# A selective scan whose state inputs are made for two states at a time, and whose products with C are added in pairs on GpSimd

## The edit

TensorE makes the inputs of a pair together: the diagonals of the two states are interleaved to 256 columns, so one matmul with one block of dt u as weights gives both states, step by step in turn, and each scan reads every second column. The four matmuls of a pair go to two PSUM banks, two to each; the middle bank (2) serves every pair, banks 1 and 3 alternate. GpSimd adds the two products of every pair, and TensorE adds one sum per pair. The 16 columns of B are turned from the projected rows, which ScalarE copies out of PSUM, in place of a matmul of their own. The row of C now passes through bank 0, in order with the projections, and ScalarE's copies of the projections come a step earlier.

```diff
-        self.xp, self.Crow, self.diag, self.diagD = a.ring(2, 2, 258), a.ring(4, 512), a.ring(4, 512), a.new(4, 128)
+        self.xp, self.Crow, self.diag, self.diagD = a.ring(2, 2, 258), a.ring(4, 512), a.ring(2, 4, 256), a.new(4, 128)
...
-        order = front[0] + front[1] + [(kind, h, j) for h in range(2) for kind in ("z", "out") for j in range(4)]
-        self.number, self.alone = {use: n for n, use in enumerate(order)}, len(front[0])
...
+        self.alone = len(front[0])
+        at = {0: 0, 1: 1, 2: 2, 3: 3, 7: 4, 8: 5, 9: 6, 10: 7, 11: 8, 12: 9, 13: 10, 15: 11, 16: 12, 17: 13, 18: 14}
+        order = list(front[0])
+        for n in range(self.FIRST, self.LAST):
+            if n > self.FRONT[0][1][-1]:
+                order += [front[1][at[ph]] for h, ph in self.during(self.FRONT, n) if h and ph in at]
+                order += [("z", h, ph) for h, ph in self.during(self.GATES, n) if ph < 4]
+                order += [("out", h, ph // 2) for h, ph in self.during(self.BACK, n) if ph % 2 == 0]
+            if n in self.spread_at:
+                if n > 0:
+                    order.append(("spread", *self.spread_at[n]))
+        self.number = {use: n for n, use in enumerate(order)}
...
@@ -2282,13 +2292,45 @@
     def read_item(self, eng, i):
         sig, (h, s, c) = self.sig, self.items[i]
         eng.wait_ge(sig["m scan"], i + 1)
-        eng.wait_ge(sig["m spread"], 16 * h + s + 1)
-        eng.wait_ge(sig["m total"], i - 4)
+        self.crow_made(eng, h, s)
+        if i % 2:
+            eng.wait_ge(sig["m paired"], (i - 3) // 2)
+        else:
+            eng.wait_ge(sig["m total"], i - 4)
         return eng.e.tensor_tensor(self.y[i % 5], self.st[i % 3], self.Crow[s % 4], ALU.mult)
 
     def free(self, t, u):
 
         t.wait_ge(self.sig["m kept"], u - 1 if u < self.alone else u)
...
+
+    def made(self, n):
+
+        m, j = divmod(n, 2)
+        first = 512 + 512 * (m % 2)
+        return self.g.PS[:, first:first + 1024].rearrange("p (t j) -> p j t", j=2)[:, j, :]
+
+    def crow_made(self, eng, h, s):
+
+        if ("spread", h, s) in self.number:
+            eng.wait_ge(self.sig["m kept"], self.number["spread", h, s] + 1)
+        else:
+            eng.wait_ge(self.sig["m spread"], 2 if h == 0 else 0)
+
+    def pe_inputs(self, t, m, part):
+
+        sig, (h, s, i) = self.sig, self.items[2 * m]
+        t.wait_ge(sig["m kept"], self.number["turn", h, i] + 1)
+        t.wait_ge(sig["m diagonal"], 16 * h + s + 2)
+        t.wait_ge(sig["m scan"], 2 * m if part else 2 * m - 2)
+        if part:
+            t.wait_ge(sig["m spread"], 2)
+        bank = self.ps[2 if part else 1 + 2 * (m % 2)]
+        for c in range(2):
+            b = 2 * (part ^ (m % 2)) + c
+            o = t.e.matmul(bank[:, c * 256:(c + 1) * 256], self.dtuT[h][:, i, b * 128:(b + 1) * 128],
+                           self.diag[s // 2 % 2][:, b, :], start=True, stop=True)
+        if part:
+            o.then_inc(*sig.up("m bu", 2))
...
                 elif ph == 9:
                     u = self.number["columns", h, 0]
                     self.free(t, u)
+                    t.wait_ge(sig["m kept"], self.number["rows", h, 1] + 1)
                     for b in range(4):
-                        for i in range(4):
-                            m = e.matmul(self.bank(u)[:, b * 16:(b + 1) * 16], self.xc[h][:, i, b * 128:(b + 1) * 128],
-                                         Wx[:, i, 128:144], start=i == 0, stop=i == 3)
+                        m = e.transpose(self.bank(u)[:, b * 16:(b + 1) * 16], self.tmp[4][0:16, b * 128:(b + 1) * 128],
+                                        g.C[0:16, 0:16])
                     m.then_inc(*sig.up("m made"))
...
-            if 0 <= n < self.N:
-                h, s, i = self.items[n]
-                t.wait_ge(sig["m kept"], self.number["turn", h, i] + 1)
-                t.wait_ge(sig["m diagonal"], 16 * h + s + 1)
-                t.wait_ge(sig["m scan"], n - 1)
-                for b in range(4):
-                    m = e.matmul(ps[1 + 2 * (n % 2)][:, b * 128:(b + 1) * 128],
-                                 self.dtuT[h][:, i, b * 128:(b + 1) * 128], self.diag[s % 4][:, b * 128:(b + 1) * 128],
-                                 start=True, stop=True)
-                m.then_inc(*sig.up("m bu"))
+            if 0 <= n < self.N and n % 2 == 0:
+                self.pe_inputs(t, n // 2, 0)
             if n in self.spread_at:
                 h, s = self.spread_at[n]
                 t.wait_ge(sig["m rows split"], h + 1)
                 t.wait_ge(sig["m selector"], 1)
-                t.wait_ge(sig["m spread"], 16 * h + s)
-                e.matmul(ps[2][:, :], self.sel[0:96, 16 + s:17 + s].to_broadcast([96, 128]), self.bc[h][0:96, :], start=True,
-                         stop=True).then_inc(*sig.up("m rows"))
+                if n > 0:
+                    self.free(t, self.number["spread", h, s])
+                else:
+                    t.wait_ge(sig["m spread"], s)
+                e.matmul(ps[0 if n > 0 else 2][:, :], self.sel[0:96, 16 + s:17 + s].to_broadcast([96, 128]), self.bc[h][0:96, :],
+                         start=True, stop=True).then_inc(*sig.up("m made" if n > 0 else "m rows"))
+            if 0 <= n < self.N and n % 2:
+                self.pe_inputs(t, n // 2, 1)
             if 0 <= n - 5 < self.N:
...
-                if i % 2:
-                    self.read(t, n - 4)
-                    e.matmul(ps[4 + i][:, :], g.ident, self.y[n % 5], start=False, stop=s == 15).then_inc(*sig.up("m total"))
-                elif s % 2:
-                    t.wait_ge(sig["m paired"], (n - 5) // 4 + 1)
+                if s % 2:
+                    t.wait_ge(sig["m paired"], (n - 5) // 2 + 1)
                     e.matmul(ps[4 + i][:, :], g.ident, self.y[n % 5], start=False, stop=s == 15).then_inc(*sig.up("m total", 2))
...
                 v.wait_ge(sig["m a"], i + 1)
                 v.wait_ge(sig["m bu"], i + 1)
                 self.read(v, i - 2)
-                e.tensor_tensor_scan(self.st[i % 3], self.a[i % 3], ps[1 + 2 * (i % 2)][:, :], 0.0, ALU.mult,
+                e.tensor_tensor_scan(self.st[i % 3], self.a[i % 3], self.made(i), 0.0, ALU.mult,
                                      ALU.add).then_inc(*sig.up("m scan"))
...
-        u = self.number["rows", h, 1]
-        b = self.bank(u)
-        v.wait_ge(sig["m made"], u + 1)
-        v.wait_ge(sig["m kept"], u)
-        v.step(e.tensor_copy(bc[0:96, :], b[0:96, :]).then_inc(v.own, 1))
+        v.wait_ge(sig["m kept"], self.number["rows", h, 1] + 1)
+        v.step(e.tensor_copy(bc[0:96, :], r[0:96, :]).then_inc(v.own, 1))
         for p0 in (32, 64):
             v.wait_ge(v.own, v.n)
-            v.step(e.tensor_tensor(r[p0:p0 + 32, :], b[p0:p0 + 32, :], bc[p0:p0 + 32, :], ALU.subtract).then_inc(v.own, 1))
+            v.step(e.tensor_tensor(r[p0:p0 + 32, :], r[p0:p0 + 32, :], bc[p0:p0 + 32, :], ALU.subtract).then_inc(v.own, 1))
             v.wait_ge(v.own, v.n)
-            m = e.tensor_copy(bc[p0:p0 + 32, :], r[p0:p0 + 32, :])
-            if p0 == 32:
-                v.step(m.then_inc(v.own, 1))
-            else:
-                m.then_inc(*sig.up("m kept"))
-        v.wait_ge(sig["m kept"], u + 1)
+            v.step(e.tensor_copy(bc[p0:p0 + 32, :], r[p0:p0 + 32, :]).then_inc(v.own, 1))
+        v.wait_ge(v.own, v.n)
...
+            if n - 1 in self.spread_at:
+                self.spread(a, n - 1, *self.spread_at[n - 1])
             for h, ph in self.during(self.FRONT, n):
-                if 1 <= ph < 5:
-                    i = ph - 1
+                if ph < 4:
+                    i = ph
...
-                elif ph == 8:
+                elif ph == 7:
                     u = self.number["rows", h, 0]
                     a.wait_ge(sig["m made"], u + 1)
                     a.wait_ge(sig["m kept"], u)
                     if h:
                         a.wait_ge(sig["m made"], self.number["dt", 0, 3] + 1)
                     e.activation(self.D, self.bank(u)[:, :], ACT.Copy).then_inc(*sig.up("m kept"))
-                elif ph == 10:
+                elif ph == 8:
+                    u = self.number["rows", h, 1]
+                    a.wait_ge(sig["m made"], u + 1)
+                    a.wait_ge(sig["m kept"], u)
+                    a.wait_ge(sig["m rows split"], h)
+                    e.activation(self.tmp[4][0:96, :], self.bank(u)[0:96, :], ACT.Copy).then_inc(*sig.up("m kept"))
...
+                elif ph == 9:
                     u = self.number["columns", h, 0]
...
-                if 11 <= ph < 15:
-                    i = ph - 11
+                if 10 <= ph < 14:
...
-                if 1 <= ph < 5:
-                    u = self.number["z", h, ph - 1]
+                if ph < 4:
+                    u = self.number["z", h, ph]
...
-            if n - 1 in self.spread_at:
-                h, s = self.spread_at[n - 1]
-                r = 16 * h + s
```

(43 more changed lines are left out.)

## The program it belongs to

```python
xz = x @ W_in
xp, z = jnp.split(xz, 2, axis=-1)
xc = lax.conv_general_dilated(jnp.transpose(xp, (0, 2, 1)), conv_w, (1,), [(1, 1)], feature_group_count=d, ...)
xc = jax.nn.silu(jnp.transpose(xc + conv_b[None, :, None], (0, 2, 1)))
x_dbl = xc @ W_x
dt_in, Bm, Cm = x_dbl[..., :R], x_dbl[..., R:R + S], x_dbl[..., R + S:]
dt = jax.nn.softplus(dt_in @ W_dt + b_dt)
A = -jnp.exp(A_log)

def step(h, ins):
    u_t, dt_t, B_t, C_t = ins
    dA = jnp.exp(dt_t[:, :, None] * A)
    h = dA * h + dt_t[:, :, None] * B_t[:, None, :] * u_t[:, :, None]
    y_t = jnp.einsum('bds,bs->bd', h, C_t)
    return (h, y_t)
_, yT = lax.scan(step, h0, xsT)
y = jnp.swapaxes(yT, 0, 1) + xc * D
return (y * jax.nn.silu(z)) @ W_out
```

## Where the time went without the edit

| | value |
|---|---|
| median of 3 runs (2355.11 to 2363.13) | 2360.46 us |
| span of the profiled execution | 2361.9 us |
| TensorE, VectorE, ScalarE, GpSimd busy, whole span | 85%, 66%, 49%, 42% |
| scans: first start, last start | 1194.2 us, 1485.5 us |
| one scan (L2422), 128 of them | 1,214 ns mean |
| one product with C on VectorE (L2287), 64 | 816 ns mean |
| one product with C on GpSimd (L2287), 64 | 1,491 ns mean |
| columns of B, first half (L2326), on the chain that ended last | 4.27 us at 1162.08 us |

### Its profile

How to read it: one execution, slowest core, us unless ns; L and a number is a source line. 1 busy time by engine, 2 the same in 40 slices (tenths; PEclk the granted TensorE clock), 3 DMA queues, 4 the chain that set the end, 5 groups by cost and what they waited for, 6 DMA issues and landing times.

```text
span 2361.9 us, 38397 instructions
## 1 busy us (share of the span) xinstructions
PE 2001.9 (85%) x13457; PEld 1445.2 (61%) x13457; DVE 1547.3 (66%) x4059; ACT 1150.6 (49%) x2563; POOL 989.3 (42%) x1470
## 2 busy tenths in 40 slices
PE   5999957899994699965678899589999999997991
PEld 4888844566652456542256577368788787774670
DVE  4876657456668455656586779578888888765333
ACT  2357647334437434327475657155555655552330
POOL 3248751112113212210033446366766767764445
PEclk9999978999985799975689999899999999998996
DMA  7124430000000210010000000411111111135543
GB/s 263 45 70 140 152 120 1 1 2 2 2 30 0 103 53 2 2 38 1 0 1 1 1 1 1 158 41 41 49 51 45 41 41 46 46 98 168 122 135 105
DMA packets 57694, 130.97 MB, mean 55 GB/s; under 512 B 6656, under 2 KB 23552, under 8 KB 55520
## 3 DMA queue, kind: packets, MB, share of 16 engines
q1 hardware_dynamic: 52656, 115.80, 14.4%
q0 software_dynamic: 4560, 12.46, 2.5%
q10 hardware_dynamic: 288, 0.26, 0.0%
HBM read 100.31 MB, written 26.08 MB: 54 GB/s over the span
## 4 chain that ended last, share of the span: by engine, by line
PE 49%; DVE 9%; ACT 6%; issue 3%; POOL 2%; DMA 1%; SPq 0%; POOLq 0%; another core or an unknown queue 0%; DVEq 0%; ACTq 0%
PE ps L2716 4%; PE ps L2370 4%; PE ps L2738 3%; PE ps L2762 3%; PE ps L3170 3%; PE ps L2770 2%; PE ps L2707 2%; PE ps L2698 2%; PE ps L2699 2%; PE ps L2390 2%; PE ps L1112 2%; PE ps L2726 2%; PE ps L1072 2%; PE ps L2779 1%; PE ps L1139 1%
## 5 line engine op out<-in xcount | busy, mean ns | idle before, releaser
L3026 POOL TENSOR_TENSOR K<-K 128x512 f32<-128x512 f32 x128 | 145.1, 1134 | 146.4 <-DVE K L2823 146.3
L2422 DVE TENSOR_TENSOR_SCAN W<-W,ps 128x512 f32<-128x512 f32 x128 | 153.9, 1214 | 57.8 <-PE ps L2370 27.9
L1305 ACT ACTIVATE K<-ps 128x768 f32<-128x768 f32 (+1 forms) x128 | 110.5, 864 | 152.8 <-PE ps L1112 151.3
L2370 PEld LDWEIGHTS ps<-K 128*128 128x128 f32 x1024 | 135.3, 198 | 78.9 <-issue 44.4
L2287 POOL TENSOR_TENSOR W<-W,K 128x512 f32<-128x512 f32 x64 | 95.4, 1491 | 208.2 <-PE ps L2393 95.4
L2966 ACT ACTIVATE K<-ps,K 128x256 f32<-128x256 f32 x128 | 60.6, 474 | 213.3 <-DVE K L2807 213.3
L2370 PE MATMUL ps<-K 128*128 128x128 f32 x1024 | 142.1, 284 | 23.2 <-DVE W L2422 22.9
L237 POOL TENSOR_SCALAR Z<-Z 128x1 f32<-128x1 f32 x80 | 19.0, 237 | 326.9 <-DVE Z L232 326.9
L2818 DVE TENSOR_SCALAR K<-ps,K 128x128 f32<-128x128 f32 x384 | 130.9, 404 | 27.5 <-POOL K L3043 27.1
L1350 POOL CAST K<-K 128x8 bf16<-128x8 f32 x64 | 15.0, 234 | 290.5 <-issue 156.5
L2716 PE MATMUL ps<-K 128*128 128x256 f32 x512 | 131.8, 380 | 0.7 <-ACT K L2985 0.7
(11 more groups left out here) (527 smaller groups left out, 5802.5 us busy)
## 6 DMA issues: line engine op xcount, KB each, us to landing
W<-split_weights SPq DMA_DIRECT2D x32, 768.0 KB, 4.4
split_weights<-W SPq DMA_DIRECT2D x40, 384.0 KB, 2.6
W<-in_m SPq DMA_DIRECT2D x32, 256.0 KB, 4.3
results<-K SPq DMA_DIRECT2D x63, 128.0 KB
W<-split_weights SPq DMA_DIRECT2D x1, 5376.0 KB, 16.8
W<-in_wproj SPq DMA_DIRECT2D x16, 256.0 KB, 3.0
W<-in_m SPq DMA_DIRECT2D x32, 128.0 KB, 5.0
W<-split_weights SPq DMA_DIRECT2D x1, 3072.0 KB, 20.9
```

The lines of the kernel that those rows point to most:

```text
L1305: e.activation(to, made, ACT.Exp, scale=self.SCALE).then_inc(*self.up("exp"))
L2370: m = e.matmul(ps[1 + 2 * (n % 2)][:, b * 128:(b + 1) * 128], self.dtuT[h][:, i, b * 128:(b + 1) * 128], self.diag[s % 4][:, b * 128:(b + ...
L2422: e.tensor_tensor_scan(self.st[i % 3], self.a[i % 3], ps[1 + 2 * (i % 2)][:, :], 0.0, ALU.mult, ALU.add).then_inc(*sig.up("m scan"))
L3026: e.tensor_tensor(Pv, Pv, st[:, 4:6].unsqueeze(2).to_broadcast([128, 2, 256]), ALU.mult).then_inc(*sig.up("x scaled"))
```

## Measured

The kernel now needs 1.1% more time.

| | before | after |
|---|---|---|
| median of the runs beside each other | 2361.8 us | 2384.22 us |
| ratio to before, 95% interval | | 1.0107 (1.0085 to 1.0128) |
| the same kernel once more, in a later round | 2357.79 us | 2377.92 us, 1.0088 (1.0061 to 1.0114) |
| span of the profiled execution | 2361.9 us | 2386.9 us |
| TensorE, VectorE, ScalarE, GpSimd busy, whole span | 85, 66, 49, 42% | 83, 65, 48, 44% |

The account below looks back on a forecast made before the run. It took TensorE to bound most of the loop, and TensorE and VectorE both its last stretch. 12 + 8 + 4 + 3 - 9 = 18 us gained gave 2342 us, 8 times in 10 between 2320 and 2361.

Parts of the forecast that it names:

- TensorE needs 0.74 us less per pair, and 20 us of that come back where it is the busiest engine: Two loop stretches where TensorE is busiest: 3.33 us per pair before, 2.59 after; 12 and 8 us counted as gained.
- The refill of the shared bank costs a little more than the contention, in the last stretch only: Last stretch: the middle bank is refilled only after the pair's last scan, adding a little beyond 3.7 us per pair.
- VectorE's product meets GpSimd's in every pair and takes 1.27 us: Last stretch: GpSimd's product begins with the scan that also releases VectorE's product with C, which then takes 1.27 us each time.
- The last stretch loses 9 us: 1425 to 1485 us: pair from about 3.25 to 3.7 us and a little more; 18.7 pairs times 0.5 us lost.
- The columns of B as transposes save 4 us in the loop and 3 ahead of it: Second half's columns of B become small transposes, 4 us gained; the same ahead of the loop takes about 3 from 4.27 us.
- The other outcome that the prediction described, 2384 us by contention, refill and a falling clock in all 64 pairs: Whole loop: 0.8 us per pair lost, 51 us against 27 gained; slower by over 0.3% given a chance of 0.16.

## Looking back

### Why the prediction was wrong

The main cause of the slower kernel is the PSUM bank that all pairs share (a pair is two states of one channel block; bank 2 holds half of the inputs of every pair). That half can be written only after the second scan of the pair before, and both of the next scans read it, so TensorE and VectorE take turns: from the end of two scans to the next scan 1.28 us pass, and VectorE's product with C covers only 0.58 of them. In the last stretch the pair went from 3.36 us (scans 96 to 120) to 3.61 us. With each pair in two banks of its own, and nothing else different in number or size of the instructions (block 3's part of the output is then not the reference's), the pair took 3.09 us, the loop of the scans 292.7 us instead of 313.8 and 309.7 in two traces of the changed kernel, and the kernel 2365.19 us, a ratio of 1.0006 to the one before.

Point by point:

- **TensorE needs 0.74 us less per pair, and 20 us of that come back where it is the busiest engine.** This is the step that failed. The saving itself was sized about right: from scan 88 to 120, at a granted clock of 1.00, TensorE was busy 2.14 us per pair with inputs and 1.57 with sums before, and 1.99 and 1.02 after, 0.70 us less. But TensorE could no longer run ahead with it. Before, each scan had a bank of its own turn and TensorE filled one while VectorE read the other. After, half of each pair's inputs cannot be made ahead: the scans' idle time went from 57.8 to 89.4 us, TensorE's wait for a scan ahead of the inputs from 23 to 48 us. The stretch from scan 24 to 88, in which most of the 20 us were to come back, lost 15.9 us (12.2 in the second trace). Nor did the gain appear with the pairs in banks of their own: that stretch then took 158.3 us, against 152.1 before, and 153.7 us when both halves of a pair's inputs also stood ahead of the projections. So the bank explains the slower kernel, and why the gain stays out even without it is open.
- **The refill of the shared bank costs a little more than the contention, in the last stretch only.** The wait was seen, but priced as a small addition there. It sets every pair of the last stretch: with the row of C moved to a bank of its own the pair stayed at 3.61 us, and with TensorE again adding both products for blocks 1 and 3 the wait ahead of a scan stayed at 0.70 us. And it costs outside it: from scan 24 to 64 the kernel with separate banks took 101.4 us, against 109.2 and 105.5.
- **VectorE's product meets GpSimd's in every pair and takes 1.27 us.** Wrong: all 64 took 666 ns on average. They do meet, but VectorE's starts first (1472.90 against 1473.07 us) and GpSimd's pays, 1.63 us against 1.27 for the same product alone. In the kernel before, a GpSimd addition was already running when VectorE's product took its 1.27 us. The Trainium skill, "SBUF — State Buffer", section "SBUF: two separate sides", says that VectorE (with two SBUF inputs) and a GpSimd instruction that reads SBUF contend for a shared pair of ports, and that whichever starts first holds it for its whole instruction. By that, the order of the starts decides who pays, and the trace agrees on who pays; the amount is 0.36 us of an overlap of 0.50, less than the whole overlap that the rule would give.
- **The last stretch loses 9 us.** Too much: 4.9 us from scan 88 on, since the pair went from 3.36 to 3.61 us and not from 3.25 to 3.75.
- **The columns of B as transposes save 4 us in the loop and 3 ahead of it.** In direction right: the four scans 20 to 24, where the columns were made, took 13.4 instead of 21.7 us, and the first scan came about 2 us earlier after the stage's last input. But the scans 0 to 20 beside the projections lost 10 us, and the two nearly cancel in the first stretch (74.3 against 72.6 us). Most of that loss is not the shared bank: with banks apart 8.7 us of it stayed. Part of it is the order on TensorE: a pair's second half stands behind the projections, and the first scan waits for both. With both halves moved ahead, 6.4 of those 8.7 us came back by scan 20, though 4.4 of them were lost again by scan 24.
- **What was not forecast at all: the row of C in bank 0.** It queues behind turned blocks that ScalarE has not yet copied (one wait of 6.84 us). With a bank of its own the loop took 303.3 us, 10.5 or 6.4 less than in the two traces of the changed kernel; beside separate banks for the pairs it is worth only 2.4 us (292.7 to 290.3).
- **The other outcome that the prediction described, 2384 us by contention, refill and a falling clock in all 64 pairs.** The time fits, its story only in part: the refill is the cause, contention does not set the pair, and the clock stayed at 1.00 in the last stretch, where the pair lost 0.25 us and not 0.8. From scan 24 to 64 it fell from 0.98 to 0.86 and, in the second trace, 0.88; with the pairs' banks apart that stretch took 101.4 us instead of 105.5, both at 0.88. The 5.7 us by which it stays above the kernel before may be the price of the clock; no run separates it.
- **GpSimd adds every pair.** No price was set behind the loop, and there is one: TensorE's last sum waits for GpSimd's last product and addition, and the first output projection ran at half pace, 3.42 instead of 1.97 us. From the last scan's end to the kernel's end 881.4 us passed instead of 875.1; with TensorE again adding both products for blocks 1 and 3 it was 875.1 again. The traces show where 3.2 us of the 6.3 go, up to the stage's last addition; the rest is lost in code that the change left alone, and its cause stays open. So the two traces' difference of 25.0 us is 22.4 in the loop up to the end of the last scan and 6.3 behind it, less 3.7 ahead.

Open: whether GpSimd's extra additions cost anything inside the loop. With TensorE adding for blocks 1 and 3 again the kernel took 2371.25 us (ratio 1.0056, 1.0033 to 1.0078), the changed kernel 1.0107 and 1.0088 in its two comparisons, but the traces' loops (310.2 against 313.8 and 309.7) differ by no more than two traces of the changed kernel do.

### What to carry to other kernels

When two engines hand a buffer back and forth, count how many steps the producer can be ahead before and after the change; here a saving of 0.70 us per pair on the producer brought nothing while the change took its last step ahead away. Price the handover as a chain (end of the last reader, refill, start of the next reader) and compare it with what the reader can do meanwhile: here 1.28 us against 0.58. When several kinds of work come to share one bank in a fixed order, look for the slowest reader among them: here the row of C waited 6.84 us for a copy of something else. And where an added step feeds the last result, follow it past the loop: here the stage's last addition came 3.2 us later after the last scan.

### What the runs showed of the hardware

- A scan over 512 columns that reads every second fp32 column across two PSUM banks takes 1,209 ns, and 1,214 ns over one bank without gaps: the stride cost nothing.
- The same product with C costs VectorE 0.67 us where it starts 0.16 to 0.17 us ahead of GpSimd's (all 64 in the changed kernel), and 1.27 us where a GpSimd addition is already running and has some 0.7 us to go. With the pairs' banks apart the addition has 0.38 us to go when VectorE's product starts, and that takes 0.92 us.
- Eight fp32 records of 256 columns, soon after a wait of 6.84 us, took 3.62 us at a granted clock of 0.50, and 1.99 us at 1.00, where the waits are under 1 us.
